# Softmax of an attention block: row sums and reciprocals by VectorE, the maximum as a bias of ScalarE's exponentials

### What is the reference?

```python
h = concat([tok(x), txt], axis=1)                    # (16, 114, 256)
h = h + attn(_layernorm(h, axis=-1), w_attn, w_proj)
h = h + ffn(_layernorm(h, axis=-1), gate_w, w1, b1, w2, b2)

# attn: 16 heads, DK = 16
attn = einsum('bhqd,bhkd->bhqk', q, k) * DK ** (-0.5)
attn = where(mask, -inf, attn)                       # causal
attn = softmax(attn, axis=-1)
out  = einsum('bhqk,bhkd->bhqd', attn, v)
out  = einsum('btc,oc->bto', out.transpose(0, 2, 1, 3).reshape(b, t, c), w_proj)

# ffn: 8 experts, each token goes to the expert of its largest router logit
out = sum over e of where(expert_idx == e, expert_w, 0) * (gelu(x @ w1[e] + b1[e]) @ w2[e] + b2[e])
```

### What does the change do?

VectorE still takes the maxima but no longer subtracts: it scales the small tile of maxima by -1/4. ScalarE takes the exponential directly from the score bank, one instruction a head, with that tile's column as bias and the factor 1/4 as scale. VectorE sums the exponentials over keys (queries on partitions), takes the reciprocals of these 16 sums a query, and spreads each over the 16 columns of its head. TensorE transposes the spread tile in two pieces, ScalarE copies it to SBUF, and VectorE multiplies the output by it as before. The matmuls with ones go. The order of ScalarE's and VectorE's work in a step changes with it. Left out of the diff are declarations and the setup of the matrix of ones.

```diff
...
@@ -192,6 +191,10 @@
         mv2 = sb("mv2", [T, 2, 2])
         rs2 = sb("rs2", [T, 2, 2])
         smax = sb("smax", [T, PAIRS, HG])
+        shift = sb("shift", [T, PAIRS, HG])
+        psum = sb("psum", [T, EC, PAIRS, 2])
+        prec = sb("prec", [T, EC, PAIRS * 2])
+        spread = sb("spread", [T, EC, PAIRS * 2, DK])
         logits = sb("logits", [T, B, X])
         lmax = sb("lmax", [T, B])
...
@@ -302,9 +304,12 @@
         pT_ps = sem("pT_ps")
         pT_copied = sem("pT_copied")
         pT2_copied = sem("pT2_copied")
-        sums_ps = sem("sums_ps")
+        summed = sem("summed")
+        recips_done = sem("recips_done")
+        recips_spread = sem("recips_spread")
+        rsum_ps = sem("rsum_ps")
+        rsum_copied = sem("rsum_copied")
         pv_ps = sem("pv_ps")
-        rsum_done = sem("rsum_done")
         o_done = sem("o_done")
         proj_ps = sem("proj_ps")
...
@@ -718,28 +718,42 @@
 
                 def exponentiate(g):
                     act.wait_ge(shifted, NG * f + g + 1)
-                    act.activation(probs[:, g, :, :], probs[:, g, :, :], ACT.Exp, scale=float(DK) ** -0.5)\
-                       .then_inc(exp_done, 1)
-
+                    if g == 0 and not early(f, 1):
+                        act.wait_ge(pT_ps, NG * f)
+                        act.wait_ge(summed, NG * f)
+                    for h in range(HG):
+                        ins = act.activation(probs[:, g, h, :], bank[2 + g][0:T, h * T:(h + 1) * T], ACT.Exp,
+                                             bias=shift[:, g, h:h + 1], scale=float(DK) ** -0.5)
+                    ins.then_inc(exp_done, 1)
+
+                if f is not None:
+                    exponentiate(0)
                 if r is not None:
                     copy_x2T(r)
                 if isinstance(s, int) and s == FIRST + 2:
                     exp_logits(0, 0, FIRST)
                     keep_ranks()
                 if f is not None:
-                    exponentiate(0)
                     exponentiate(1)
-                    copy_pT(0)
                     exponentiate(2)
                     exponentiate(3)
+                    copy_pT(0)
                     copy_pT(1)
                     if n is None:
                         copy_pT(2, pT2_copied)
+                if n is not None:
+                    copy_q(n)
+                if f is not None:
                     copy_pT(3)
                 if n is not None:
-                    copy_q(n)
                     copy_k(n, 0)
                     copy_k(n, 1)
+                if f is not None:
+                    act.wait_ge(rsum_ps, f + 1)
+                    if not early(f, 1):
+                        act.wait_ge(o_done, f)
+                    act.activation(rsum, OX[:, EC * T:2 * EC * T], ACT.Copy).then_inc(rsum_copied, 1)
+                if n is not None:
                     copy_v(n, 1 - par, more=m is not None)
                 if m is not None:
                     copy_xnT(m, par)
...
@@ -975,7 +988,7 @@
                                 ins.then_inc(scores_ps, 1)
                 if r is not None:
                     if b is not None:
-                        pe.wait_ge(rsum_done, b + 1)
+                        pe.wait_ge(rsum_copied, b + 1)
                     normed_T(r, par)
                 if isinstance(s, int) and s == FIRST + 2:
                     early_ranks()
@@ -1009,19 +1022,18 @@
                     probs_copied(3)
                     if b is not None:
                         pe.wait_ge(resid_done, b + 1)
-                        pe.wait_ge(rsum_done, b + 1)
+                        pe.wait_ge(o_done, b + 1)
                     if r is not None:
                         pe.wait_ge(logit_kept, r + 1)
                     pe.wait_ge(v_copied, f + 1)
                     if n is None:
                         pe.wait_ge(tokens_tagged, 1)
                         tell(V[:, 0:2 * EARLY], tagged1, FIRST, 0, 2).then_inc(tokens_ps, 1)
-                    for v in range(2):
-                        for j in range(PAIRS):
-                            out = OX[32 * j:32 * j + 32, EC * T:2 * EC * T]
-                            ins = pe.matmul(out, ones_pair[:, v, :], probsT[:, j, :, v, :],
-                                            start=(v == 0), stop=(v == 1), skip_group_check=True)
-                    ins.then_inc(sums_ps, 1)
+                    pe.wait_ge(recips_spread, f + 1)
+                    for c in range(EC):
+                        ins = pe.transpose(OX[:, (EC + c) * T:(EC + c + 1) * T],
+                                           spread[:, c, :, :].rearrange("p h d -> p (h d)"), ident[0:T, 0:T])
+                    ins.then_inc(rsum_ps, 1)
                     for c in range(EC):
                         for v in range(2):
                             for j in range(PAIRS):
@@ -1434,58 +1446,56 @@
                     dve.tensor_reduce(smax[:, g, :], bank[2 + g][0:T, 0:HG * T].rearrange("p (h t) -> p h t", h=HG),
                                       AX.X, ALU.max).then_inc(max_done, 1)
 
-                def subtract_largest(g):
+                def shift_largest(g):
                     dve.wait_ge(max_done, NG * f + g + 1)
-                    if g == 0 and not early(f, 1):
-                        dve.wait_ge(pT_ps, NG * f)
-                    dve.tensor_tensor(probs[:, g, :, :],
-                                      bank[2 + g][0:T, 0:HG * T].rearrange("p (h t) -> p h t", h=HG),
-                                      smax[:, g, :].unsqueeze(2).to_broadcast([T, HG, T]),
-                                      ALU.subtract).then_inc(shifted, 1)
+                    dve.tensor_scalar(shift[:, g, :], smax[:, g, :], -float(DK) ** -0.5, None, ALU.mult)\
+                       .then_inc(shifted, 1)
+
+                def add_up(g):
+                    dve.wait_ge(exp_done, NG * f + g + 1)
+                    dve.tensor_reduce(psum[:, :, g, :],
+                                      probs[:, g, :, :].rearrange("p (c v) t -> p c v t", c=EC), AX.X, ALU.add)\
+                       .then_inc(summed, 1)
 
                 if ending:
                     dve.wait_ge(tokens_ps, 1)
                     read_tokens(V, 0, EARLY)
                 if b is not None:
-                    dve.wait_ge(sums_ps, b + 1)
-                    dve.reciprocal(rsum, OX[:, EC * T:2 * EC * T]).then_inc(rsum_done, 1)
-                if f is not None and b is not None:
+                    dve.wait_ge(pv_ps, b + 1)
+                    dve.wait_ge(rsum_copied, b + 1)
+                    if not early(b, 1):
+                        dve.wait_ge(proj_ps, b)
+                    dve.tensor_tensor(oT.rearrange("p k t -> p (k t)"), O[:, 0:EC * T], rsum,
+                                      ALU.mult).then_inc(o_done, 1)
+                if f is not None:
                     largest(0)
                     largest(1)
-                if b is not None:
-                    dve.wait_ge(pv_ps, b + 1)
-                    dve.wait_ge(rsum_done, b + 1)
-                    if not early(b, 1):
-                        dve.wait_ge(proj_ps, b)
-                    dve.tensor_tensor(oT.rearrange("p k t -> p (k t)"), O[:, 0:EC * T], rsum, ALU.mult)\
-                       .then_inc(o_done, 1)
-                if f is not None:
-                    if b is None:
-                        largest(0)
-                        largest(1)
-                    subtract_largest(0)
+                    shift_largest(0)
                     if routing:
                         compare_counts()
                     largest(2)
                     if routing:
                         sum_full()
-                    subtract_largest(1)
+                    shift_largest(1)
                     if routing:
                         end_full()
                     largest(3)
                     if routing:
                         cap_full()
-                    subtract_largest(2)
+                    shift_largest(2)
                     if routing:
                         compare_blocks(EARLY, early_end[0:1, 1:])
                         early_slots()
-                    subtract_largest(3)
+                    shift_largest(3)
                     if routing:
                         count_ends(EARLY)
                         find_left_over()
                         keep_experts(0, EARLY)
                 if isinstance(s, int) and s + LN1_EARLY < len(LN1_GROUPS):
                     ln1_statistics(s + LN1_EARLY)
+                if f is not None:
+                    add_up(0)
+                    add_up(1)
                 if choosing:
                     keep_logits(r)
                 if ending:
@@ -1513,6 +1523,19 @@
                     if ending:
                         weight_piece(first_part, 1)
                     dve.wait_ge(ln2_chain, b + 1)
+                if r is not None and not choosing:
+                    keep_logits(r)
+                if b is not None:
```

(24 more changed lines are left out.)

### What did one profiled run look like?

The page is one execution under the profiler, slowest core; times in us unless marked ns, Lnnn a source line. Parts: engine busy times, 40 slices in busy tenths (PEclk is TensorE's granted clock), DMA queues, the critical chain, the costliest instruction groups (busy, mean ns, idle before and its releaser), DMA issues.

```text
span 378.7 us, 9671 instructions
## 1 busy us (share of the span) xinstructions
PE 349.7 (92%) x3332; PEld 302.3 (80%) x3332; DVE 282.2 (75%) x570; ACT 192.0 (51%) x471; POOL 103.6 (27%) x176
## 2 busy tenths in 40 slices
PE   4989998898999999999994799999999999999991
PEld 3567666787788787878872599899999999999991
DVE  1857688998888888888899627438787887878860
ACT  1571355544555555555554145246565665656640
POOL 5542522122222222222000400423333425224221
PEclk9989999999999999999998699999999999999998
DMA  7471079900000000000002695955655647563100
GB/s 186 147 234 50 23 236 350 333 31 27 26 26 25 25 25 25 25 25 25 25 27 73 235 326 209 366 193 156 231 210 197 248 166 257 181 212 121 37 2 0
DMA packets 24346, 50.30 MB, mean 133 GB/s; under 512 B 2130, under 2 KB 14587, under 8 KB 24195
## 3 DMA queue, kind: packets, MB, share of 16 engines
q1 hardware_dynamic: 20699, 41.56, 32.8%
q0 software_dynamic: 2816, 7.64, 6.1%
q10 hardware_dynamic: 808, 0.79, 0.7%
HBM read 43.78 MB, written 6.62 MB: 133 GB/s over the span
## 4 chain that ended last, share of the span: by engine, by line
PE 77%; DVE 12%; DMA 5%; issue 2%; ACT 1%; SPq 0%; POOL 0%; DVEq 0%; POOLq 0%; ACTq 0%
PE bank L1060 20%; PE bank L1072 13%; PE bank L879 5%; PE bank L818 5%; PE bank L951 5%; PE bank L971 4%; PE bank L891 4%; PE bank L1085 4%; PE bank L1022 4%; DVE w_ring L1441 3%; PE bank L1029 3%; DVE smax L1434 3%; DMA rows_room<-token_rows,from_row 3%; PE bank L885 3%; PE bank L987 2%
## 5 line engine op out<-in xcount | busy, mean ns | idle before, releaser
L1060 PE MATMUL bank<-blkT,w_ring 128*128 128x128 f32 x704 | 83.6, 277 | 0.0
L1060 PEld LDWEIGHTS bank<-blkT,w_ring 128*128 128x128 f32 x704 | 82.0, 194 | 0.2
L766 ACT ACTIVATE rows_room<-bank,b1T 128x128 f32<-128x128 f32 x176 | 49.8, 366 | 27.8 <-PE bank L1060 27.8
L721 ACT ACTIVATE w_ring<-w_ring 114x456 f32<-114x456 f32 x64 | 36.3, 582 | 32.8 <-DVE w_ring L1441 32.7
L756 ACT ACTIVATE w_up<-experts 128x1024 fp32r x34 | 34.1, 1050 | 35.3 <-PE bank L1072 32.2
L561 POOL DMA_INDIRECT rows_room<-token_rows,from_row x22 | 22.6, 1027 | 78.7 <-DVE blk_out L1586 72.6
L1434 DVE TENSOR_REDUCE smax<-bank 114x4 f32<-114x456 f32 x64 | 38.6, 624 | 4.8 <-PE bank L971 4.5
L503 POOL TENSOR_TENSOR rs<-mv,eps 114x1 f32<-114x1 f32 (+2 forms) x23 | 4.4, 191 | 130.5 <-DVE mv L1526 98.7
L1573 DVE TENSOR_TENSOR w_low<-experts,w_up 128x1024 fp32r<-128x1024 f32 x34 | 40.0, 1218 | 0.1
L1072 PE MATMUL bank<-w_up,act_up 128*128 128x256 f32 x136 | 39.8, 293 | 0.0
L1441 DVE TENSOR_TENSOR w_ring<-bank,smax 114x456 f32<-114x456 f32 x64 | 38.5, 621 | 0.0
(11 more groups left out here) (177 smaller groups left out, 643.6 us busy)
## 6 DMA issues: line engine op xcount, KB each, us to landing
w_ring<-in_L_ffn_w_dram SPq DMA_DIRECT2D x22, 1024.0 KB, 5.1
experts<-in_L_ffn_w_dram SPq DMA_DIRECT2D x8, 1024.0 KB, 11.9
token_rows<-work SPq DMA_DIRECT2D x16, 228.0 KB
experts<-in_x_dram SPq DMA_DIRECT2D x3, 576.0 KB, 7.3
rows_room<-in_txt_dram SPq DMA_DIRECT2D x1, 1232.0 KB
attn_w<-in_L_ffn_b_dram SPq DMA_DIRECT2D x1, 1024.0 KB, 9.4
experts<-in_L_tok_W_proj_dram ACTq DMA_DIRECT2D x2, 384.0 KB, 5.6
experts<-in_L_attn_w_attn_dram SPq DMA_DIRECT2D x1, 768.0 KB, 4.7
```

The lines of the kernel that those rows point to most:

```text
L721: act.activation(probs[:, g, :, :], probs[:, g, :, :], ACT.Exp, scale=float(DK) ** -0.5)\
L766: ins = act.activation(actT[:, par, c, :], bank[2 * par + c // 4][:, c % 4 * 128:(c % 4 + 1) * 128], ACT.Gelu, bias=b1T[:, bass.ds(e * FC ...
L1060: ins = pe.matmul(bank[2 * par + n][:, j * 128:(j + 1) * 128], w1_now[:, slot, c, f * 128:(f + 1) * 128], blkT[:, par, c, :], start=(c == ...
```

### How fast was the old version?

| What | Value |
|---|---|
| Time, median of 3 runs | 380.45 us (380.0 to 383.34) |
| Profiled execution: time, span | 380.39 us, 378.7 us |
| Mean granted TensorE clock | 0.979 of full speed |
| Busy: PE, DVE, ACT, POOL | 349.7, 282.2, 192.0, 103.6 us |
| Chain that ended last: PE, DVE, DMA, ACT | 77%, 12%, 5%, 1% of the span |
| Copy by ACT, 456 columns (L715), 228 columns (L666) | 546 ns, 355 ns mean |
| Two transposes by PE (L924) in one step | 0.42 us |
| Reciprocal by DVE, 228 columns (L1451), x16 | 25.2 us busy, 1573 ns mean |
| Subtraction of the maximum by DVE (L1441), x64 | 38.5 us busy |

### What happened to the run time?

New time over old: 1.0426, so slower.

| | before | after |
|---|---|---|
| Time, median | 380.79 us | 397.56 us (395.88 to 400.78, 4 runs) |
| Ratio to before | | 1.0426, 95% interval 1.0389 to 1.0463 |
| Profiled execution: time, span | 380.39, 378.7 us | 400.78, 399.1 us |
| Mean granted TensorE clock of it | 0.979 | 0.954 |

The change makes the kernel 4.3% slower. The profiled execution after is the longest of its four, 3.2 us above the median.

The account below looks back on a forecast made before the run. The prediction took ScalarE, on the serial loop of the four score banks, to bound the step: 10.9 us for 9.76, 1.1 longer, over 15 to 16 steps 17 us more than 380.79, so 397 us, range 385 to 408.

Parts of the forecast that it names:

- TensorE gives back 0.4 us a step: Attention step: 16 sum matmuls (0.80 us) leave TensorE, two transposes (0.42 us) come, about 0.4 us less with overlap.
- the waits of a few tenths a step: Attention loop before: TensorE is busy nearly throughout a 9.76 us step, its waits a few tenths each.
- Four narrow exponentials take about 1.08 us a group: ScalarE, attention step: four exponentials of 114 columns replace one of 0.58 us, 0.5 us more a group, 2.0 a step.
- VectorE is about even: Attention step: VectorE loses four subtractions and a 1.57 us reciprocal, gains shifts, sums, small reciprocal and spreading copy.
- let ScalarE's last copy end the step: Attention step: ScalarE's last copy ends 9.15 us after the scores start (7.63 before); next scores about 1.75 us later.
- Fifteen to sixteen longer steps, the rest unchanged: Attention loop: 15 to 16 steps, each 1.1 us longer, give 17 us; the expert stage is unchanged.
- longer waits may cost clock: TensorE in the attention loop: its longer waits may cost clock on top; no size given.
- The other side: Attention loop: narrow exponentials cost about 0.2 us each, TensorE stays the bound, 0.4 us a step return, 374 us; faster 0.08.

### Why the prediction's time was right, and where its account was not

The forecast was 397 us, in a range of 385 to 408; 397.56 us was measured, 1.0426 times the time before (1.0389 to 1.0463). The direction, the size and the first half of the mechanism held; but the end of the step was put down to the wrong engine, and a quarter of the loss in the profiled run (5.3 of 20.4 us of span) lay outside the steps.

**The cause.** Two engines make the attention step longer, one behind the other on the serial loop of the four score banks. ScalarE's exponentials, one a head instead of one a group, take 1.10 us a group for 0.58; VectorE's sums, reciprocal and spreading come behind them and ahead of its copy of group 2, which TensorE needs. A plain step grew from 9.76 to 10.77 us. With one exponential a group the kernel took 393.27 us, with the sums cut to 8 of the 114 keys 386.04 us, with both 370.35 us, less than the 380.79 us of before. So these two costs make up more than the whole loss, and each alone keeps the step long: with the exponentials short VectorE still holds a plain step at 10.12 us, with the sums short ScalarE holds it at 10.42 us, with both short it is 9.34 us.

**Who costs what, and where.** With the exponentials' half of the change (no subtraction, the maximum as a bias of one exponential a head) put alone into the kernel before, it took 388.71 us: +8.7 us of the whole change's +9.6 us in the ten plain steps of the profiled runs, and next to nothing elsewhere. The loss in the first five steps (+5.9 us) and from the last scores on (+5.3 us) comes with the other half, the sums and the new order of work: it stayed, at +5.4 and +5.2 us, with one exponential a group. With the sums cut short the first five steps were 1.8 us shorter than before, but +3.8 us stayed behind the last scores, so that cutting the sums gave back only 1.5 us of that part.

**TensorE gives back 0.4 us a step: held.** With both costs cut the step is 9.34 us against 9.76, 0.42 us less, for the same exchange of the ones matmuls for two transposes. TensorE's matmuls fill the plain steps of both (78.31 of 78.33 us before, 83.96 of 84.04 us with both costs cut), so the difference is TensorE's own work; the waits of a few tenths a step that the forecast named for the kernel before are not in its matmul rows.

**Four narrow exponentials take about 1.08 us a group: held.** The trace after has 1.10 us for four. The Trainium skill ("ScalarE: Activation LUTs", section What ACT_TABLE_LOAD costs) gives about 280 ns plus 0.833 ns a column for an activation with a bias operand, less about 93 ns where neighbours overlap; an estimate by that page is 375 ns for one of 114 columns and 282 ns in a row. The trace is near it on the duration of one, 376 ns in the mean with the exponentials' half alone (408 ns with the whole change), and shows less in a row: 66.8 us busy for 256 with the whole change, or 261 ns each.

**VectorE is about even: the step that failed.** Summed over the program it was better than even (269.7 us busy for 282.2). But of what it lost, the four subtractions lay ahead of or beside the exponentials, and the long reciprocal lay across the start of the next scores; what it gained, the sums, the small reciprocal and the spreading, waits for exponentials, and most of it came behind the last of them. In the plain step VectorE's copy of group 2 ended 8.73 us after the start of the scores, ScalarE's last copy 8.23 us. The forecast had no term for VectorE there and let ScalarE's last copy end the step, at 9.15 us (its own terms add up to 9.12). That copy came 0.9 us earlier: the exponentials with the copy between them took 4.31 us (106.35 to 110.66) for 4.66, and the four copies behind them 1.58 us (110.66 to 112.24) for 2.01, as neighbours overlap in ScalarE's rows. From the later end, VectorE's, to the next scores the forecast had 1.75 us; it was 2.04 us (112.74 to 114.78), with the mask of group 2 and the two transposes still to do. The misses cancelled, 10.9 us forecast and 10.77 us measured: that the step's length came out so close is luck.

**Fifteen to sixteen longer steps, the rest unchanged: the first half held, the second failed.** The steps from the first scores to the last grew by 15.5 us in the profiled run, for 17 us forecast. In four of the first five VectorE also does a norm's statistics, now ahead of the sums. In the second step TensorE waited 1.60 us for the copy, and the granted clock was 0.88; the fifth, without statistics, took 11.52 us at a clock of 0.85, for 10.77 us at 1.00 in a plain step. So part of this loss is clock. With the sums cut to 8 keys TensorE's waits for the copy in these steps were at most 0.54 us, and the clock stayed at 1.00. Another 5.3 us came behind the last scores, in the routing: TensorE's first look-up of tokens came 13.98 us after the last scores, for 11.50 us before, and the first 32 matmuls of the expert stage took 6.42 us for 4.78 us. With the sums cut the look-up came 12.20 us after the last scores. VectorE also sat idle there for 1.66 us until ScalarE had copied a count of tokens, which the new order puts behind the first four exponentials. How much of the 5.3 us that order and the clock cost was not taken apart. That longer waits may cost clock had been said, without a size.

**The other side**, narrow exponentials of 0.2 us and TensorE as the bound, did not come: they took 0.26 us each in a row. Cheaper exponentials would not have sufficed either: with one a group, 0.57 us in a row, VectorE still held the step at 10.12 us.

### What carries over to other kernels?

On a serial loop, ask not whether an engine's total work grows but which side of the loop's longest wait it moves to: VectorE had less to do and became the last to finish, since its new work waits for ScalarE's. Here the tails of two engines ended within half a microsecond; removing one gave back 4.3 or 11.5 us, removing both 27.2 us. In such a case test them together before calling one harmless. Splitting one activation into four costs about 0.5 us a time here, to be weighed against the subtraction of 0.62 us on VectorE that it saves.

### What did the runs show of the hardware?

TensorE's clock turned a wait into a larger loss. With the sums on VectorE but the subtractions and the one wide exponential a group kept, TensorE waited 2.57 us for VectorE's copy in the step read, the granted clock was 0.89 from 130 to 225 us, and the matmuls behind the wait ran nearer to the lower of the two levels (1.2 and 2.4 GHz): 1.59 us for 1.00, 1.79 us for 1.04. In the kernel after, a wait of 0.80 us in the plain steps left the clock at 1.00; behind the wait of 1.60 us in an early step the same value matmuls took 1.75 us. The length of one wait does not settle it: with one exponential a group the value matmuls right behind a wait of 2.46 us took 1.00 us, and only the scores after them 1.88 us. In these runs the clock took from the steps in which VectorE was already late.
